# Feed-forward summed in the attention's bank, and decay's product moved ahead of the fifth mix

**Trace summary.** One profiled execution on the slowest core, in us unless ns is written; L12 is line 12 of the kernel. 1 busy time (PEld: TensorE's weight loads), 2 busy tenths in 40 slices (PEclk: granted clock), 3 DMA queues, 4 the chain that ended last, 5 costly groups with the idle time before them and its releaser, 6 DMA issues.

```text
span 114.5 us, 2543 instructions; the slowest of 8 cores (113.3 to 114.5 us)
## 1 busy us (share of the span) xinstructions
PE 103.7 (91%) x931; PEld 76.3 (67%) x931; DVE 75.0 (66%) x257; ACT 69.1 (60%) x197; POOL 30.4 (27%) x61
## 2 busy tenths in 40 slices
PE   6949979999999999999989999999798999989690
PEld 4834735555447787794768858898586999567480
DVE  5029649998447747998569994640737299963822
ACT  2202069787867686997948987784744733351550
POOL 4001206622582194000696000000006319200000
PEclk9999999999999999999999999999999999999999
DMA  2155789999999520000000000000000000000001
GB/s 79 39 169 139 169 264 310 329 286 321 312 345 311 222 91 12 0 0 6 0 0 0 3 0 6 0 0 0 0 9 0 0 0 0 6 0 0 0 0 46
DMA packets 4094, 9.93 MB, mean 87 GB/s; under 512 B 1041, under 2 KB 2674, under 8 KB 3698
## 3 DMA queue, kind: packets, MB, share of 16 engines
q1 hardware_dynamic: 4072, 9.77, 27.3%
q10 hardware_dynamic: 10, 0.00, 0.0%
HBM read 9.64 MB, written 0.13 MB: 85 GB/s over the span
## 4 chain that ended last, share of the span: by engine, by line
PE 55%; DVE 18%; DMA 10%; ACT 9%; issue 4%; SPq 3%; DVEq 0%; ACTq 0%
DMA BITS<-in_bits_dram 10%; ACT AREA L622 4%; PE PS L1241 4%; PE PS L1255 4%; DVE AREA L916 4%; PE PS L1125 3%; DVE AREA L1024 3%; PE PS L1493 3%; PE PS L1502 3%; DVE AREA L907 2%; PE PS L1213 2%; PE PS L1422 2%; PE PS L1464 2%; PE PS L1358 2%; PE PS L1549 2%
## 5 line engine op out<-in xcount | busy, mean ns | idle before, releaser
L1125 PE MATMUL PS<-FILLER 128*128 128x256 bf16 x159 | 24.3, 287 | 1.1 <-POOL FILLER L394 0.9
L1125 PEld LDWEIGHTS PS<-FILLER 128*128 128x128 bf16 x159 | 15.2, 103 | 6.3 <-issue 1.9
L622 ACT ACTIVATE AREA<-AREA,NMX 128x128 f32<-128x128 f32 x32 | 12.4, 391 | 2.0 <-DVE NMX L916 1.9
L779 DVE TENSOR_REDUCE NMX<-PS 128x2 f32<-128x512 f32 x16 | 10.3, 682 | 1.0 <-PE PS L1213 0.9
L555 ACT ACTIVATE AREA<-PS 128x512 f32<-128x512 f32 x16 | 9.0, 596 | 2.3 <-PE PS L1241 2.0
L916 DVE CUSTOM_DVE_ANT_0 AREA<-AREA,FILL 128x128 f32<-128x128 f32 x32 | 7.9, 300 | 0.3
L489 POOL TENSOR_TENSOR WORK<-WORK,SX 128x256 f32<-128x256 f32 x2 | 1.4, 724 | 24.6 <-ACT WORK L667 24.1
L464 POOL TENSOR_SCALAR KS<-WO,WOM 128x256 f32<-128x256 f32 x4 | 3.6, 920 | 10.8 <-DVE CT L932 10.8
L622 ACT ACTIVATION_READ_ACCUMULATOR AREA<-AREA,NMX 128x1 f32 x32 | 6.1, 189 | 0.0
L1241 PE MATMUL PS<-QS,KS 64*128 64x256 bf16 x32 | 5.5, 272 | 0.2 <-ACT QS L549 0.2
L1213 PE MATMUL PS<-KS,QS 64*128 64x256 bf16 x32 | 5.0, 271 | 0.3 <-ACT QS L541 0.2
(11 more groups left out here) (323 smaller groups left out, 253.7 us busy)
## 6 DMA issues: line engine op xcount, KB each, us to landing
W<-in_w_ff_dram SPq DMA_DIRECT2D x2, 1024.0 KB, 16.0
W<-in_w_dram SPq DMA_DIRECT2D x1, 2048.0 KB, 14.8
WH<-in_wh_dram SPq DMA_DIRECT2D x2, 768.0 KB, 15.8
SEL<-in_sel_dram SPq DMA_DIRECT2D x1, 704.0 KB, 15.1
row<-in_rows_dram SPq DMA_DIRECT2D x1, 640.0 KB, 13.4
WO<-in_wo_dram SPq DMA_DIRECT2D x1, 512.0 KB, 18.3
BITS<-in_bits_dram SPq DMA_DIRECT2D x2, 192.0 KB
fst<-in_first_dram SPq DMA_DIRECT2D x1, 256.0 KB, 3.0
```

The source lines that it names most:

```text
L622: last = s.activation(SM[:, a, h, :], SM[:, a, h, :], ACT.Exp, bias=NMX2[:, a, h:h + 1], scale=-1.0, accum_out=RS2[:, a, n:n + 1])
L779: v.tensor_reduce(NMX[:, :, h], pair(h % 3), AX.X, ALU.max, negate=True).then_inc(s_max, 1)
L1125: mm(pair(bank)[:, 0, :].rearrange("p (r n) -> p r n", r=2), FILLER[:, :], FILLER[:, :].unsqueeze(1).to_broadcast([P, 2, P]), start=True, ...
```

**Starting point.**

| what | value |
|---|---|
| time, median of 3 runs | 116.13 us |
| lowest and highest of the 3 | 115.89 and 127.78 us |
| time of the profiled execution | 116.25 us |
| its span, slowest core (core 7) | 114.5 us |
| spans of the 8 cores | 113.3 to 114.5 us |
| TensorE busy | 103.7 us (91%) |
| VectorE busy | 75.0 us (66%) |
| ScalarE busy | 69.1 us (60%) |
| matmuls of zeros (L1125), all of the kernel | 159, 24.3 us |

**Reference program.**

```python
# third layer, its end
x = x + cross_out
ln_out = layernorm(x, ln3_s, ln3_b)
mlp_out = gelu(ln_out @ w1 + b1) @ w2 + b2
return x + mlp_out

# fourth layer, its start
xa = _ln(x, ln1_w, ln1_b)
sx = jnp.concatenate([state[:, 1:2] - xa[:, :1], xa[:, :-1] - xa[:, 1:]], axis=1)
xxx = jnp.tanh((xa + sx * maa_x) @ maa_w1).reshape(b, l, 5, DM)
xxx = jnp.einsum('blfd,fde->blfe', xxx, maa_w2)
xm = xa[:, :, None] + sx[:, :, None] * (maa_stack + xxx)
xk, xw, xv, xr, xg = (xm[:, :, j] for j in range(5))
w = jnp.exp(-jnp.exp(time_decay + jnp.tanh(xw @ td_w1) @ td_w2)).reshape(b, l, h, s_)
r = (xr @ Wr.T).reshape(b, l, h, s_)
k = (xk @ Wk.T).reshape(b, l, h, s_)
v = (xv @ Wv.T).reshape(b, l, h, s_)
g = jax.nn.silu(xg @ Wg.T)
# then a scan over the sequence: s = k v + w s
```

**Change tried.** The third layer's second product accumulates onto the attention's sum in AO_BANK, and b2 is added there by an identity product, once the statistics of the layer norm are taken; the addition on VectorE, the identity product in front of the second layer and the call of four fillers ahead of the first layer are gone. Decay's low-rank product and its tanh stand in front of the fifth mix's product, and two calls of fillers (three and two) among the projections are gone.

```diff
@@ ScalarE
                 if f == MIX_G:
                     act.wait_ge(tanh_mm, 2)
                     s.activation(TXB[:, :], PS[0:DM, 2, 0:C], ACT.Tanh).then_inc(tanh_ready, 1)
+                    act.wait_ge(tanh_mm, 3)
+                    s.activation(TD[:, :], PS[0:DD, 0, 0:C], ACT.Tanh).then_inc(tanh_ready, 1)
                 act.wait_ge(mix_mm, 4 + i)
                 for e in range(2):
                     s.activation(XMX[:, f, e, :], half(MIX_BANK[f], 0)[:, e, :], ACT.Identity,
                                  bias=cv("stack", 2 * f + e)).then_inc(mr_ready, 1)
-            act.wait_ge(tanh_mm, 3)
-            s.activation(TD[:, :], PS[0:DD, 0, 0:C], ACT.Tanh).then_inc(tanh_ready, 1)
@@ VectorE
                                 ALU.mult).then_inc(ff_scaled, 1)
-                if j == 0:
-                    v.tensor_tensor(X4B[:, :], after_attention, rv("b2"), ALU.add).then_inc(res_ready, 1)
...
-            ln(3, PS[:, 0, 0:N], ("l3ln1_s", "l3ln1_b"), 
-               lambda: v.tensor_scalar(X5D[:, :], PS[:, 0, 0:N], 2.0, None, ALU.mult).then_inc(res_ready, 1))
+            ln(3, PS[:, AO_BANK, 0:N], ("l3ln1_s", "l3ln1_b"),
+               lambda: v.tensor_scalar(X5D[:, :], PS[:, AO_BANK, 0:N], 2.0, None, ALU.mult).then_inc(res_ready, 1))
@@ TensorE
             attention(1)
-            ln_done(2)
+            pe.wait_ge(ln_var, 3)
+            mm(PS[:, AO_BANK, 0:N], IDENT[:, :], rv("b2"), start=False, stop=False, skip_group_check=True)
+            pe.wait_ge(ln_act, 3)
+            pe.wait_ge(ln_dve, 3)
             pe.wait_ge(w1_in, 16)
...
-            pe.wait_ge(res_ready, 2)
-            mm(PS[:, 0, 0:N], IDENT[:, :], X4B[:, :], start=True, stop=False)
             pe.wait_ge(late_in, 16 * LATE)
             for o in range(FF // P):
                 pe.wait_ge(ff_act, o + 1)
-                last = mm(PS[:, 0, 0:N], HF[:, o, :], W2[:, o, :], start=False, stop=(o == FF // P - 1))
+                last = mm(PS[:, AO_BANK, 0:N], HF[:, o, :], W2[:, o, :], start=False, stop=(o == FF // P - 1), skip_group_check=True)
...
                 if f == MIX_G:
                     low_rank(PS[0:DM, 2, 0:C], slice(P, NF * DM))
+                    pe.wait_ge(mixed_wvk, 1)
+                    for c in range(2):
+                        last = mm(PS[0:DD, 0, 0:C], TW1[:, c, :], XMX[:, MIX_W, c, :], start=(c == 0), stop=(c == 1))
+                    last.then_inc(tanh_mm, 1)
                     pe.wait_ge(tanh_ready, 2)
...
-            pe.wait_ge(mixed_wvk, 1)
-            for c in range(2):
-                last = mm(PS[0:DD, 0, 0:C], TW1[:, c, :], XMX[:, MIX_W, c, :], start=(c == 0), stop=(c == 1))
-            last.then_inc(tanh_mm, 1)
-            keep_warm(3, 2)
...
             last.then_inc(td2_mm, 1)
-            keep_warm(2, 2)
             pe.wait_ge(mixed_wvk, 3)
...
-            pe.wait_ge(res_ready, 3)
+            pe.wait_ge(res_ready, 2)
             mm(PS[:, TM_BANK, 0:N], IDENT[:, :], X5D[:, :], start=True, stop=False)
```

**Effect.** New time over old: 0.9894, so faster.

| | before | after |
|---|---|---|
| time, median | 116.06 us (115.89 to 127.78, 4 runs) | 114.88 us (114.86 to 114.91, 4 runs) |
| ratio to before | | 0.9894, 95% interval 0.9878 to 0.9910 |
| spans of the 8 cores | 113.3 to 114.5 us | 111.8 to 113.1 us |
| matmuls of zeros | 159, 24.3 us | 150, 23.0 us |
| TensorE busy | 103.7 us | 103.7 us |

Now and then a run of any of these kernels is some us longer, with a lower granted clock on a core or a die (the 127.78 us above is the highest time before): the ratios leave such runs out, and where a profiled run was one, the lines are of a core that was not slowed.

What follows compares the result with a forecast made beforehand. TensorE's order of work was taken to be on the chain of waits in both changed places. 116.13 us less 0.3 (feed-forward) and 0.8 (projections) gave 115.0 us, range 114.4 to 115.9 us.

Steps and rivals of the forecast that it cites:

- Feed-forward: Before the second layer: the 0.43 us identity product leaves the chain, the new b2 product sticks out 0.1 us; net 0.3 us.
- Fillers: Among the projections: two filler runs of 0.43 and 0.32 us leave the chain, and all 0.75 us is gained.
- Decay's product moved ahead: Projections: decay's product, input ready at 86.18, fills most of TensorE's wait for the fifth tanh; about 0.05 us gained.
- no wait took the fillers' place: Projections: decay's tanh finishes before the first value projection ends, so no wait replaces the removed fillers.
- The later fifth mix: Projections: the fifth mix comes some 0.4 us later, but its projection has microseconds of slack.
- What follows: After the projections: VectorE's products and scans, next on the chain, start sooner by the 0.8 us gained there.
- The other side: Up to the spreads' end: without fillers TensorE's clock halves over 4 us, about 119 us; unlikely, 0.02 for over 2% slower.
- The sum: Whole kernel: 0.3 us from the feed-forward and 0.8 us from the projections, taking 116.13 us to 115.0 us.

**Why the prediction was right, and where a step of it failed.**

The forecast was 115.0 us (114.4 to 115.9), with a chance of 0.93 for a change of less than 2%; 114.88 us was measured, 1% less than before. The main cause of the gain is that TensorE's work on the path got shorter in two stretches. From the statistics of the third layer's last norm to those of the fourth layer's first norm, an identity product left the path: 9.09 us became 8.70. From there to VectorE's first copy into a spread bank, five fillers went, which brought 0.37 us, and decay's product was moved into a wait for a tanh, which brought 0.23: 11.17 us became 10.57. These 0.39 and 0.60 us are the same on all eight cores, and nothing is given back in the 20.7 us behind them.

- **Feed-forward, forecast 0.3 us, measured 0.39.** The mechanism was as forecast: the identity product left the path and the b2 product went where TensorE had waited among fillers. The price of that product was mis-sized. I had let 0.1 us of it stick out and rounded the rest down. It took 0.70 us on the chain where that of the product that went had been 0.43, but it took them in the place of the fillers and the wait, and the first layer's main run started only 0.03 us later. With this part of the change alone the first stretch took 8.70 us instead of 9.09, and the second stayed at 11.17 to 11.18.

- **Fillers, forecast 0.75 us, measured 0.37. This step failed.** I took the fillers' 0.43 and 0.32 us on the chain for pure loss. With the two runs of fillers taken out alone, the second stretch fell from 11.17 to 10.80 us only, because the value and the key projection rose from 0.45 to 0.64 us each, 0.19 us given back twice. The fillers used the whole array, as the projections do, and had stood between them and products on other parts of it. So they had paid a price for that change of shape, 0.10 us in each run of fillers, and the projections pay 0.19. That the shape sets it, and not the semaphore waits, is shown by the run in which decay's second product was widened to 128 rows by zeros: this product and the key projection behind it fell from 0.64 to 0.45 us each, with all waits of the stretch kept, and the stretch shrank from 10.57 to 10.19 us. The Trainium skill, page "TensorEngine Tiling (Array Packing)", section "Key Properties", says: "Changing tiling mode (not just tile) drains the TensorE". From 64x128 to 128x128 is such a change. The traces agree in so far as a group of four float32 matmuls of 128 columns took 0.19 us longer behind a change of mode; that TensorE empties itself in this time is what the page says, and no trace here shows it.

- **Decay's product moved ahead, forecast 0.05 us, measured 0.23.** The mechanism held, and the size was far too small. In the kernel before, the mixed input was ready at 86.18 us while the fifth mix, which waited for its tanh, started at 86.47 only; the whole of that time, but for some 0.05 us between engines, was filled. The product moved alone, with all fillers kept, took the second stretch from 11.17 to 10.94 us. In the kernel after, decay's tanh ended at 86.44 us, before its second product started at 87.41, so no wait took the fillers' place, as forecast. The later fifth mix cost nothing behind the stretch, as forecast: the rest of the kernel kept its length.

- **What follows.** VectorE's products and scans started earlier by all that TensorE had gained, as forecast: from the first copy into a spread bank to the last pair of instructions on the output tile both kernels took 20.7 us.

- **The other side.** The strongest way to a slower kernel, about 119 us, was that without the fillers TensorE's granted clock would halve. It did not come: the granted clock is 1.00 in both stretches without them, and 1.00 behind.

- **The sum.** 1.1 us was forecast and 1.0 us was found on the path. It was close because two errors cancelled: the fillers brought 0.38 us less than forecast, the moved product and the feed-forward 0.27 us more. So it is luck that the sum came within 0.1 us. The median fell by 1.2 us; the 0.2 us left were not found in what the change touches. In the profiled executions the stretch ahead of the change was shorter too, though both kernels run the same instructions there, and the cause stays open. Without these 0.2 us the time would be some 115.1 us, inside the range as well.

**What to carry to other kernels.**

Before fillers or small products are taken off TensorE's path, write down the part of the array (rows by columns) of what stands on each side. Where it differs, some of the filler's time comes back as a gap. A product whose shape breaks a run of full ones can be cheaper when widened with zeros: here it took 0.38 us off the stretch, for two memsets at the start (the whole kernel took 114.61 us against 114.88, with intervals that overlap). When a wait is filled with work that must be done anyway, the gain is the time between the moment this work's input is ready and the moment at which the wait had ended.

**What the runs showed of the hardware that had not been expected.**

- Four matmuls of 128 columns in float32 took 0.45 us on the chain where the part of the array used was that of the group before, and 0.64 us where its rows or columns differed. This was seen for 32x128 to 128x128, 128x64 to 128x128, 128x128 to 64x128 and 64x128 to 128x128; the last two were also undone by an edit, with zeros. The price was not the same for all groups: two or three bf16 fillers took 0.10 us more behind a change than the 0.11 us each that they took without one.
- In a run of one shape the first weight load of the next group started well under the matmuls before it, 0.27 us ahead of their end on the chain, and 0.44 us after the first load of the group before. Across a change of shape it started only 0.07 us ahead of that end, and 0.64 us after the load before.
- Decay's second product was not slower on 128 rows than on 64 with the same columns; between neighbours of 128 rows it took 0.45 us instead of 0.64.
